# Moving the first expert rows ahead of the first spectral squares and roots in a two-layer mixture kernel

## What was changed

The first rows are turned before the small `nyq` products, and the first `w1` and the second turn come before the squares and roots of chunks 0 and 1. All attention work stands one block later against the expert blocks (`ch = n` in place of `n + 1`), the pairs of `magnitudes` stand in the odd blocks, and the spectra of chunk 3 are loaded in block 1 in place of block 0. The `nyq` products move to PSUM banks 5 and 7, and ScalarE issues one tiny gelu during the routing, which brings its table in. The amount of arithmetic is otherwise the same.

```diff
-            banks.take(("nyq_upto",), 2)
-            banks.take(("nyq_total",), 3)
+            banks.take(("nyq_upto",), 5)
+            banks.take(("nyq_total",), 7)
...
     some(5)
+    add("gelu_table")
     add("route1_choose")
...
     some(len(ahead))
-    spectra(0)
-    spectra(1)
+    add("xg_turn", 0)
     add("nyq")
-    for ch in range(2):
-        add("magnitudes", ch)
-    add("bind", 0)
-    spectra(2)
-    add("xg_turn", 0)
     for n in range(NSLOT):
-        ch = n + 1
+        ch = n
         if n + 2 < NSLOT:
             add("load_rows1", n + 2)
         add("w1", n)
         if n + 1 < NSLOT:
             add("xg_turn", n + 1)
+        if n == 0:
+            for first in range(2):
+                spectra(first)
+            for first in range(2):
+                add("magnitudes", first)
+        if ch < CHUNKS and n == 0:
+            add("bind", ch)
         if ch + 2 < CHUNKS:
             spectra(ch + 2)
-        if ch < CHUNKS:
+        if ch < CHUNKS and n:
             add("bind", ch)
         add("w2", n)
-        if n % 2 == 0:
+        if n % 2:
             for later in (ch + 1, ch + 2):
                 if later < CHUNKS:
                     add("magnitudes", later)
-        if ch - 1 < CHUNKS:
+        if 0 <= ch - 1 < CHUNKS:
             add("inverse", ch - 1)
...
+            elif what == "gelu_table":
+                e.activation(shift[:, 0:1], shift[:, 0:1], ACT.Gelu_apprx_tanh)
```

## What the kernel has to compute

```python
# second attention, over spectra of length 256 (fft of q, k, v)
unit = lambda x: ifft(fft(x) / (abs(fft(x)) + 1e-8)).real
query, keys, values = unit(x @ Wq.T + bq), unit(x @ Wk.T + bk), unit(x @ Wv.T + bv)
s = cumsum(bind(keys, values), axis=1)
out = unbind(s, query)
# second experts: 8 experts, each row goes to its best 2
h = gelu(x @ W1[e] + b1[e])
y = h @ W2[e] + b2[e]
output = output + y * combine_w[..., e:e + 1]
```

## Baseline

| | |
|---|---|
| time, median of 3 | 1186.38 us |
| lowest | 1185.76 us |
| the profiled execution, own time | 1189.8 us |
| its span | 1187.7 us |
| granted TensorE clock, mean | 0.941 |
| PE busy | 1038.5 us (87%) |
| DVE busy | 641.4 us (54%) |
| ACT busy | 525.1 us (44%) |
| POOL busy | 367.3 us (31%) |
| PE share of the chain that ended last | 69% |

### Profiler output for the unedited kernel

One profiled execution on the slowest core, in us unless ns is written; L12 is line 12 of the kernel. 1 busy time (PEld: TensorE's weight loads), 2 busy tenths in 40 slices (PEclk: granted clock), 3 DMA queues, 4 the chain that ended last, 5 costly groups with the idle time before them and its releaser, 6 DMA issues.

```text
span 1187.7 us, 16520 instructions
## 1 busy us (share of the span) xinstructions
PE 1038.5 (87%) x6152; PEld 891.5 (75%) x6152; DVE 641.4 (54%) x1379; ACT 525.1 (44%) x1078; POOL 367.3 (31%) x352
## 2 busy tenths in 40 slices
PE   3468999999999937886999999999999999999940
PEld 2347788888888825675877888888888888889930
DVE  7578776776777748585976547466400000000028
ACT  4324655554555455514554455444233323332445
POOL 1046445454545520003244123232223323322200
PEclk9779999999999978877999999999999999999975
DMA  9915133433444354353365325243555975555848
GB/s 297 261 66 171 49 101 122 144 105 115 126 129 121 114 190 161 121 225 126 137 255 217 146 102 203 103 170 134 204 198 192 362 304 199 202 206 193 331 144 281
DMA packets 100911, 208.65 MB, mean 176 GB/s; under 512 B 9850, under 2 KB 86150, under 8 KB 95840
## 3 DMA queue, kind: packets, MB, share of 16 engines
q1 hardware_dynamic: 89264, 176.27, 42.8%
q0 software_dynamic: 11568, 31.34, 8.0%
HBM read 159.86 MB, written 49.75 MB: 176 GB/s over the span
## 4 chain that ended last, share of the span: by engine, by line
PE 69%; DVE 12%; DMA 7%; ACT 5%; SPq 3%; issue 2%; POOL 0%; POOLq 0%; ACTq 0%; DVEq 0%
PE PS L1185 17%; PE PS L1175 16%; PE PS L1074 6%; PE PS L909 6%; PE PS L959 4%; PE PS L1013 3%; PE PS L968 2%; PE PS L1040 2%; PE PS L1084 2%; PE PS L1026 2%; PE PS L1051 2%; DMA Z<-z_dram 2%; DMA xg<-xn_dram,token_of 1%; SPq L2205 1%; SPq L2206 1%
## 5 line engine op out<-in xcount | busy, mean ns | idle before, releaser
L1175 PE MATMUL PS<-xgT,WE 128*128 128x256 f32 (+1 forms) x1248 | 259.4, 366 | 15.5 <-ACT xgT L1977 8.2
L1990 ACT ACTIVATE hT<-PS,WE 128x256 f32<-128x256 f32 (+1 forms) x312 | 139.8, 454 | 276.7 <-PE PS L1175 273.2
L1175 PEld LDWEIGHTS PS<-xgT,WE 128*128 128x128 f32 x1248 | 221.9, 193 | 46.1 <-ACT hT L1990 9.2
L1185 PE MATMUL PS<-WE,hT 128*128 128x256 f32 x1136 | 251.6, 379 | 0.0
L1185 PEld LDWEIGHTS PS<-WE,hT 128*128 128x128 f32 x1136 | 213.5, 190 | 27.7
L1730 DVE TENSOR_TENSOR y<-PS,WE 128x512 f32<-128x512 f32 (+1 forms) x39 | 25.1, 643 | 363.6 <-PE PS L1185 363.6
L2089 POOL DMA_INDIRECT result<-y,result_of x71 | 71.5, 1007 | 269.9 <-DVE y L1730 259.6
L2078 POOL DMA_INDIRECT xg<-xn_dram,token_of x71 | 73.3, 1032 | 144.4 <-DVE result_of L1646 123.1
L909 PE MATMUL PS<-XT,Wf 128*128 128x256 f32 x384 | 96.8, 411 | 0.0
L909 PEld LDWEIGHTS PS<-XT,Wf 128*128 128x128 f32 x384 | 78.5, 209 | 11.6
L2047 POOL TENSOR_TENSOR prob<-prob,row_sum 128x512 f32<-128x512 f32 x56 | 58.6, 1046 | 60.4 <-DVE row_sum L1380 60.2
(11 more groups left out here) (238 smaller groups left out, 1583.7 us busy)
## 6 DMA issues: line engine op xcount, KB each, us to landing
WE<-in_experts SPq DMA_DIRECT2D x39, 2180.0 KB, 8.9
wgu<-in_w_gate SPq DMA_DIRECT2D x32, 256.0 KB, 2.8
wgu<-in_w_up SPq DMA_DIRECT2D x32, 256.0 KB, 3.2
wdn<-in_w_down SPq DMA_DIRECT2D x32, 256.0 KB, 3.3
both<-result SPq DMA_DIRECT2D x16, 512.0 KB, 8.7
table<-zeros POOLq DMA_DIRECT2D x1, 5160.0 KB, 34.4
rows<-table SPq DMA_DIRECT2D x32, 129.0 KB, 3.1
X<-in_x SPq DMA_DIRECT2D x8, 512.0 KB, 8.8
```

What stands on the lines that cost most here:

```text
L1175: m = e.matmul(PS[:, FIRST_H_BANK + nth % HR, 0:rows], W1[n % WR][:, k, c * P:(c + 1) * P], xgT[:, n % 2, k, 0:rows], start=k == 0, stop=k ...
L1185: m = e.matmul(PS[:, u.bank, j * D:(j + 1) * D], hT[:, n % 2, c, j * P:(j + 1) * P], W2[n % WR][:, c, :], start=c == 0, stop=c == KF - 1)
L1990: e.activation(hT[:, n % 2, c, 0:rows], PS[:, FIRST_H_BANK + (KF * n + c) % HR, 0:rows], ACT.Gelu_apprx_tanh, bias=b1[n % WR][:, c:c + 1], ...
```

## Expected

TensorE was taken to set the end from the start of the second experts, so idle time around that start counts. 10.7 us gained, 13.2 lost and 0.5 saved made 2 us slower than 1186.4: 1188 us, range 1179 to 1193.

## Timing with the edit

The kernel needs nearly the same time, 0.35% more.

| | before | after |
|---|---|---|
| time, median of 34 runs | 1187.12 us | 1191.2 us |
| ratio after to before, with 95% interval | | 1.0035 [1.0023, 1.0047] |
| the profiled execution's span | 1187.7 us | 1189.6 us |
| granted TensorE clock, mean | 0.941 | 0.943 |
| PE busy | 1038.5 us | 1036.7 us |

The kernel became 0.35% slower, about 4.1 us; that is small, but the interval of the ratio lies clear of 1. Two of the 34 runs before, of 1850 and 2200 us, were slow ones; the ratio leaves them out.

The account below looks back on a forecast made before the run.

Parts of the forecast that it names:

- 13.2 lost: Second and third expert blocks: 2.3 us W2 wait, 0.8 table swap, 7.6 stall and 2.5 lowered clock.
- 10.7 and 0.5 gained: About 10.7 us gained around the start of the second experts, and 0.5 us of small stalls saved.
- What is gained at the start: Start of the second experts: nearly all the 8.21 us wait and 3 us of lowered clock go, about 10.7 us.
- The wait before the second W2: Second W2 product: its bank is free only near 580 us, behind bind of chunk 0, so it waits about 2.3 us.
- The third block's stall: Third block: its gelu comes near 598 us where TensorE wants it near 590.7, a stall of 7.6 us.
- The clock behind it: Behind the third block's stall: some 2 to 3 us of lowered clock, entered in the sum as 2.5 us.
- The wait in the second W1: Second W1 product: ScalarE's table swap costs it 0.8 us.
- the two later waits for spectra: Later stalls, such as the 2.21 us one, were said only to move by a block.
- The way to the other side: Third block: if spectra of chunk 3 land soon after bind, its stall goes and the kernel takes about 1178 us.
- the attention trails the experts so far that the order of its loads does not matter: Follow-up's rival, load moved ahead: the stall moves to a later place, kernel stays at 1188 to 1191 us; no chance given.
- the load was merely issued too late: Follow-up's rival, spectra of chunk 3: land near 589 us, stall above 6 us, kernel 1189 to 1191 us; no chance given.

## Afterwards

### Why the prediction was nearly right

It forecast 1188 us, 2 us slower than before; measured was 1191.2 us, 4.1 us slower. The mechanism came as described. Up to the third block its terms made 2.0 us of loss (13.2 lost, 10.7 and 0.5 gained), and the profiled execution shows 2.2 us there. Part of this closeness is luck, since two errors in the third block cancel.

- What is gained at the start. It said that the wait of TensorE for the first turned rows (8.21 us) nearly goes and that without this pause the clock stays up, 10.7 us together. The wait fell to 0.61 us and the first W1 from 10.11 to 7.17 us: 10.5 us. The granted clock shows the second part: 0.50, the lower of the two levels, from 563 to 568 us before; 1.00, the upper, from 551 to 559.5 us after. By the Trainium skill's page "TensorE: Matmul & The Clock Gate", section "Part 1: The HAM clock gate (the "warmup" mystery)", idleness throttles the array and activity releases it; the trace agrees.
- The wait before the second W2. It said 2.3 us, since the bias sum that frees its bank stands behind `bind` of chunk 0 on VectorE; 2.27 us were measured, and with the bias sum put first the wait was gone.
- The main cause of the outcome. It said that the spectra of chunk 3 are queued behind the weights of block 3, which wait for the same bias sum, and that the third block so stalls for 7.6 us. The stall was 8.52 us. With that one load moved ahead of the weights the stall was 0.20 us and the kernel took 1181.03 us where the kernel before took 1185.63 us beside it; the change as made is at a ratio of 1.0035 to before, with the load moved at 0.9962. The difference of these, 0.0073 or 8.7 us (by the two intervals, give or take about 2 us), is what loading these spectra behind the weights cost, and it is what turned a gain into a loss.
- What was sized wrongly. The third block's stall was 0.9 us longer than said, mostly because the spectra took 11.55 us and not 10.97 us to land. The clock behind it cost 1.73 us and not 2.5 us, which happens to make up for most of that. The wait in the second W1 was 0.63 us, near the 0.8 us said, but the two later waits for spectra, which were only to move by a block, grew by 0.5 us in sum (2.21 and 2.48 us to 2.99 and 2.19 us).
- What it did not see. In the profiled executions the wait for weights near 960 us was 0.5 us longer after, and the clock fell behind it (1.76 us against 0.07). Together that is 2.2 us. In the four kernels made from the one after, the same place had waits of 1.40 to 1.66 us with no fallen clock behind them (the 32 matmuls took 7.14 or 7.15 us). So the 1.93 us and the clock look like that one execution's; no run isolates this, and the split of the remaining 2 us between forecast and median stays open.
- The way to the other side. The prediction named it: if the spectra of chunk 3 land soon after `bind`, the kernel takes about 1178 us, 8.4 us less than before. The condition was brought about by moving the load, and the kernel took 1181.03 us, only 4.6 us less than before. It priced the third block's stall and clock right (10.1 us said, 10.05 us gone) but missed that the stall comes back in small in the fourth block, whose own spectra still stand behind weights: 2.64 us of wait and 1.69 us of lowered clock, where the kernel before has a wait of 2.21 us. That is 2.1 of the 3.8 us by which it was too hopeful; the rest is not traced to one place.
- Rivals. That the attention trails the experts so far that the order of its loads does not matter falls: one load was moved, and 8.7 us came back. That the load was merely issued too late falls too: issued after the same bias sum, but ahead of the weights, the spectra took 4.3 us to land and the kernel took 1181.87 us. Of the 8.5 us by which they were usable earlier, 1.25 us are the earlier issue and 7.3 us the missing weights. With the bias sum ahead of `bind` instead, so that the weights went out 10 us ahead of the spectra, these took 4.2 us and the kernel 1183.22 us.

### What to carry to other kernels

When work is moved ahead to fill a hole, follow what now comes later to every in-order queue that it feeds, down to the loads: here a sum on VectorE released 2.18 MB of weights just ahead of the smaller load of spectra that ScalarE, and behind it TensorE, had to have. Put the load that is needed first ahead in its queue, even where the other can be issued at the same moment, and look at the next pair too: with only the first turned round, the next one stalled TensorE for 2.64 us (turning that one as well was not tried). And when two traces are compared, count from the last work that both share before the change: the two executions here were 3.0 us apart before they reached it, and a loss of 4.9 us behind it showed as 1.9 in the spans.

### What the runs showed of the hardware

- The order within one queue decided when the small load was usable. Ahead of 2.18 MB of weights the spectra were usable 4.3 us after their issue, even with the weights issued 1.1 us behind; behind them by 0.5 us they took 11.55 us. The Trainium skill's page "DMA: Bandwidth & Descriptors", section "Two DMAs through the same engine are not ordered", says that within one queue of one DMA engine descriptors start in order; the trace agrees in so far as the load issued second was held up and the one issued first was not.
- The length of a short pause does not tell what clock it costs. In the kernel after, a wait of 2.99 us was followed by 20 matmuls in 4.58 us (granted 1.00, the upper level), a wait of 2.19 us by the same 20 in 6.27 us (0.58 in the first 2.5 us, so mostly at the lower level). Without the tiny gelu the wait at this last place was 2.20 us, and the 20 matmuls behind it took 4.58 us. After the long wait of the third block the excess over 4.58 us was 1.73 us (after 8.52 us), and 3.01 us without the tiny gelu (after 8.83 us). The Trainium skill's page "TensorE: Matmul & The Clock Gate", section "What's actually happening", calls the number of matmuls at the lower clock at a kernel's start run-variable; the trace agrees in the middle of a kernel, and a forecast of such a term should be a range.
- Swapping ScalarE's table costs 1.28 us and no more in the rows of the kernel after: the squares of chunk 3 end at 591.79 us (590.12 + 1.67), the load begins at 591.81, the roots at 593.10. The Trainium skill's page "ScalarE: Activation LUTs", section "What ACT_TABLE_LOAD costs", gives about 1283 ns for the load and 1380 ns for a drain, 2.66 us in all. The load agrees; the drain is not in this trace, and the measurement decides.
